# A hybrid SSM, mixture-of-experts and attention layer: dense and routing steps of the first expert stage reordered, scatters tied to TensorE's progress

## The chip, the cores and the metric

The kernel runs on one core of a Trainium2 chip. The metric is device time in microseconds (us). The core has five engines with queues of their own, which meet only at semaphores: TensorE (PE; its weight loads are shown as PEld), VectorE (DVE), ScalarE (ACT), GpSimd (POOL) and SyncE (SP), which here only issues DMAs. An engine executes its queue strictly in order: an instruction that waits holds up everything behind it.

## The reference, cut to what matters

The input `x` has 4 sequences of 512 tokens with 128 channels. Four residual blocks follow each other, each behind a layer norm:

```python
x = x + ssm(layernorm(x))          # state space layer: 64 complex states, scan over time
x = x + ffn(layernorm(x))          # 8 experts, top 2 of them per token     <- the change is here
x = x + attention(layernorm(x))    # 16 heads of 64, relative position bias
x = x + ffn(layernorm(x))          # the same experts again

def ffn(x):
    logits = x @ router_w.T
    topk_vals, topk_idx = top_k(logits, 2)
    g = sigmoid(topk_vals); g = g / (g.sum(-1) + 1e-10)
    for e in range(8):
        ge = sum(where(topk_idx == e, g, 0))
        out += ge * ((silu(x @ w_gate[e]) * (x @ w_up[e])) @ w_down[e])
```

## The kernel before, in words

The 2048 tokens are 16 tiles of 128 rows. The first expert stage handles them in two ways. The first three tiles (`ND` = 3) are computed "densely": every expert is applied to all three, and the result is added with a gate that is zero for experts that a token did not choose. The other 13 tiles are routed: group 0 is tiles 3 to 7, group 1 is tiles 8 to 15. For each group VectorE works out where each token's two copies go, GpSimd scatters the normalized rows to DRAM (`scatter_rows`, one indirect DMA per tile and choice: 10 for group 0, 16 for group 1), SyncE loads the sorted rows back (`load_sorted`, in two parts: the first four blocks, and then the rest), and TensorE works through 17 + 23 = 40 blocks of 128 sorted rows, each with one expert's weights. Blocks are taken in quads of up to four; a quad begins with `sorted_turn`, which transposes its rows.

The dense computation fills the time in which the routing is worked out. Per expert `e`:

- `dense_gate_up(e)` on TensorE: two halves, in each three matmuls for gate and three for up (each fp32 product is split in a high and a low part). A half's gate raises the semaphore `DN["g"]`, its up raises `DN["u"]`, so that step `e` takes them from 2e to 2e + 2. It needs the split weights of the expert (`GS["ws"]`) and the products of the step before (`DN["mul"]`), whose banks it reuses.
- `dense_silu(e)` on ScalarE and `dense_products(e)` on VectorE, one instruction per half.
- `dense_down(e)` on TensorE: 12 matmuls, which need both products of `e` and, from `e` = 2 on, `dense_add(e - 2)`, whose bank they reuse.
- `dense_add(e)` on VectorE: three instructions that add the gated result to `x`. They need the gates, which `dense_weights` and `dense_pick` work out.

The weights of each expert are split ahead: ScalarE copies the high part (`split_high`), GpSimd subtracts it from the original for the low part (`split_low`).

The routing of a group on VectorE and TensorE is `group_logits` (PE), `group_sum`, `group_max`, `group_index`, `group_mask` (DVE), `group_count` (PE), `group_start`, `group_slots` (DVE; the slots are what the scatter needs) and `group_blocks` (DVE). Beside it the layer norm of the tiles 8 to 15 is finished: `ln_apply` (ACT), `ln_turn` (PE, transposes into a bank), `ln_high` (ACT) and `ln_low` (DVE), for chunks 2 and 3 of four tiles.

The order of all this work is written out by hand, one list per engine. Before the change GpSimd does its eight `split_low`, then all 26 scatters back to back, each as soon as its group's slots are there. SyncE's list at this place is: load the sorted rows of group 0 once all ten scatters have landed; once the last dense down projection is done, start the bias band's first loads; load the sorted rows of group 1 once all sixteen have landed; then store the results of the quads. TensorE takes quad 0's `sorted_turn` before the last `dense_down`, quad 1's right behind block 0's gate and up, and that of quad q + 1 at the first block of quad q. Quad 5 is the first of group 1; its `sorted_turn` comes behind block 15, quad 6's behind block 17.

## Time and profile before

| | |
|---|---|
| median of 3 runs | 719.26 us (719.16 to 719.54) |
| the profiled execution | 719.54 us, of which its span is 717.2 us |
| PE busy | 682.3 us (95%) |
| DVE busy | 545.5 us (76%) |
| ACT busy | 452.9 us (63%) |
| POOL busy | 310.1 us (43%) |
| granted TensorE clock | full (9 tenths or more) in all 40 slices of the page |

The span runs from the first to the last instruction. "Busy" is the time in which an engine executes something; the matmuls are pipelined, so that two of them overlap in the record. The dense stage begins at about 48 us and its last down projection ends at about 85 us; the blocks of sorted rows follow until about 150 us, the attention until about 640 us, and the second expert stage ends the kernel.

### The profile page before, as it was taken

The page shows a single profiled execution, that of the slowest core. Times are in us where ns is not written, and L with a number is a line of the kernel's source. Part 1 is how long each engine was busy: PE and PEld are TensorE (multiplying, and loading weights), DVE is VectorE, ACT ScalarE, POOL GpSimd, SP SyncE. Part 2 cuts the span into 40 slices and gives each one's busy share as a digit, 9 for nine tenths or more (in the row PEclk, how much of TensorE's full clock was granted, in tenths as well). Part 3 has the DMA queues.
Part 4 walks back from the last instruction along what each step waited for, and adds up shares of the span by engine and source line. Part 5 has one row for each costly group of instructions (what it writes and reads, how often), then busy time and mean ns, then how long its engine had stood idle before and what let it go on. Part 6 is the DMA issues. An engine that isn't in the chain of part 4 may idle for free.

```text
span 717.2 us, 14147 instructions
## 1 busy us (share of the span) xinstructions
PE 682.3 (95%) x4304; PEld 478.0 (67%) x4304; DVE 545.5 (76%) x1710; ACT 452.9 (63%) x1102; POOL 310.1 (43%) x395
## 2 busy tenths in 40 slices
PE   4999999987999999998999998999999999999998
PEld 2578888864665755665666575666666566678886
DVE  7998745779988669797667678666979788477485
ACT  5755355557777677576767767667657768455554
POOL 1053671326764343334333434333355676514551
PEclk9999999999999999999999999999999999999999
DMA  9900562264000000000000000070003221032532
GB/s 229 314 5 23 163 191 61 71 205 152 23 16 1 2 1 1 1 1 1 1 0 1 1 1 1 1 196 1 1 12 104 74 80 53 23 93 76 131 81 60
DMA packets 52871, 44.02 MB, mean 61 GB/s; under 512 B 3344, under 2 KB 47248, under 8 KB 52800
## 3 DMA queue, kind: packets, MB, share of 16 engines
q1 hardware_dynamic: 49344, 36.03, 17.4%
q0 software_dynamic: 3456, 7.09, 3.4%
q8 instruction: 39, 0.64, 0.3%
q14 instruction: 32, 0.26, 0.1%
HBM read 26.96 MB, written 16.15 MB: 60 GB/s over the span
## 4 chain that ended last, share of the span: by engine, by line
PE 76%; DVE 16%; ACT 3%; issue 3%; POOL 0%; DMA 0%; DVEq 0%; POOLq 0%; ACTq 0%
PE psum L1178 15%; PE psum L1160 12%; PE psum L1145 12%; PE psum L308 8%; PE psum L310 6%; PE psum L309 6%; PE psum L825 6%; PE psum L1102 4%; PE psum L794 3%; DVE prob L1340 3%; ACT prob L1615 1%; PE psum L747 1%; DVE probT L1347 1%; DVE ln_stats L323 1%; PE psum L490 1%
## 5 line engine op out<-in xcount | busy, mean ns | idle before, releaser
L1756 POOL TENSOR_SCALAR prob<-prob,ones 128x512 f32<-128x512 f32 x256 | 174.5, 693 | 255.0 <-DVE ones L1326 254.5
L1615 ACT ACTIVATE prob<-prob,ones 128x512 f32<-128x512 f32 x256 | 183.6, 719 | 128.8 <-DVE ones L1340 128.8
L1340 DVE CUSTOM_DVE_ANT_0 prob<-psum,bias_band 128x512 f32<-128x512 f32 x256 | 161.6, 687 | 59.8 <-PE psum L1145 56.5
L1160 PE MATMUL psum<-ident,prob 128*128 128x128 f32 x1024 | 124.3, 273 | 2.2 <-DVE ones L1340 1.8
L1178 PE MATMUL psum<-probT,v 128*64 128x512 f32 x512 | 124.0, 605 | 0.0
L1160 PEld LDWEIGHTS psum<-ident,prob 128*128 128x128 f32 x1024 | 114.6, 140 | 12.7 <-issue 4.3
L1347 DVE COPY probT<-psum 128x512 f32<-128x512 f32 x128 | 82.1, 678 | 8.2 <-PE psum L1160 8.2
L1621 ACT COPY probT<-psum 128x512 f32<-128x512 f32 x128 | 74.0, 578 | 1.1 <-PE psum L1160 0.7
L834 ACT ACTIVATE silu_s<-psum 128x256 f32<-128x256 f32 x93 | 35.6, 383 | 56.0 <-PE psum L310 53.6
L841 DVE TENSOR_TENSOR hid_s<-silu_s,psum 128x256 f32<-128x256 f32 x93 | 38.8, 419 | 38.8 <-ACT silu_s L834 37.5
L1178 PEld LDWEIGHTS psum<-probT,v 128*64 128x64 f32 x512 | 31.0, 136 | 55.1 <-issue 54.2
L1145 PEld LDWEIGHTS psum<-qkT_hi 64*128 64x128 f32 x256 | 24.0, 184 | 54.1 <-issue 49.4
L1145 PE MATMUL psum<-qkT_hi 64*128 64x512 f32 x256 | 57.3, 444 | 0.9 <-ACT v L1632 0.6
L825 PE MATMUL psum<-ws_down,hT 128*128 x372 | 57.8, 278 | 0.0
L1145 PE MATMUL psum<-qkT_lo,qkT_hi 64*128 64x512 f32 x256 | 50.6, 391 | 0.0
L1145 PE MATMUL psum<-qkT_hi,qkT_lo 64*128 64x512 f32 x256 | 50.3, 389 | 0.0
L1354 DVE TENSOR_TENSOR qkT_lo<-psum,qkT_hi 128x512 fp32r<-128x512 f32 x64 | 44.0, 687 | 8.0 <-ACT qkT_hi L1610 7.9
L825 PEld LDWEIGHTS psum<-ws_down,hT 128*128 128x128 f32 x372 | 48.9, 191 | 1.3 <-issue 0.6
L1615 ACT ACTIVATION_READ_ACCUMULATOR prob<-prob,ones 128x1 f32 x256 | 48.3, 189 | 0.0
L308 PE MATMUL psum<-ws_hi,sortedT_hi 128*128 x93 | 43.7, 470 | 0.3
L1610 ACT CAST qkT_hi<-psum 128x512 fp32r<-128x512 f32 x64 | 37.2, 581 | 2.4 <-PE psum L310 1.5
L310 PE MATMUL psum<-ws_hi,sortedT_lo 128*128 x93 | 36.9, 396 | 0.0
(312 smaller groups left out, 1222.7 us busy)
## 6 DMA issues: line engine op xcount, KB each, us to landing
bias_band<-bias_rows SPq DMA_DIRECT2D x16, 448.0 KB, 8.3
ys<-y SPq DMA_DIRECT2D x16, 256.0 KB, 5.7
ws_down<-in_w_down SPq DMA_DIRECT2D x4, 512.0 KB, 7.7
ws_raw<-in_w_gate SPq DMA_DIRECT2D x2, 768.0 KB, 6.5
ws_raw<-in_w_up SPq DMA_DIRECT2D x2, 768.0 KB, 8.3
xs<-zero SPq DMA_DIRECT2D x1, 1472.0 KB, 11.2
xs<-x_norm SPq DMA_DIRECT2D x1, 1472.0 KB, 7.2
xs<-zero SPq DMA_DIRECT2D x1, 1088.0 KB, 8.6
```

The costliest lines, as they stand in the source:

```text
L308: nc.tensor.matmul(dst, lh, rh, start=start, stop=False)
L310: return nc.tensor.matmul(dst, ll, rh, start=False, stop=stop)
L825: last = nc.tensor.matmul(bank[y_home(i)][:, j * P:(j + 1) * P], hT[stage_of(i)][:, i % 3, h * P:(h + 1) * P], ws_down[stage_of(i)][:, bas ...
L1145: last = nc.tensor.matmul(bank[scores_home(n) + h][:, :], lq[rows, 0, q], rk[rows, 1, :], start=(i == 0), stop=(i == 2))
L1160: last = nc.tensor.transpose(bank[turned_home(n) + h][:, j * P:(j + 1) * P], prob[:, n % PROBS, h, j * P:(j + 1) * P], ident[:, :])
L1178: last = nc.tensor.matmul(bank[PV_BANK][h * DK:(h + 1) * DK, :], v[:, kt, col], probT[:, u % 2, h, kt, :], start=(kt == 0), stop=(kt == QT ...
L1340: nc.vector.tensor_tensor_reduce(out=prob[:, buf, h, :], in0=bank[scores_home(n) + h][:, :], in1=row_bias, scale=-1.0, scalar=NEG_START, o ...
L1347: nc.vector.tensor_copy(probT[:, u % 2, 1, :, qt * P:(qt + 1) * P], bank[turned_home(n) + 1][:, :].rearrange("p (k q) -> p k q", k=QT)).th ...
L1354: nc.vector.tensor_tensor(qkl[u % 2][:, i, :], bank[home][:, :], qkh[u % 2][:, i, :].bitcast(F32), ALU.subtract).then_inc(a_pl, 1)
L1615: nc.scalar.activation(prob[:, buf, h, :], prob[:, buf, h, :], ACT.Exp, bias=peak[:, buf, h:h + 1], scale=-1.0, accum_out=total[:, buf, h: ...
L1621: nc.scalar.copy(probT[:, u % 2, 0, :, qt * P:(qt + 1) * P], bank[turned_home(n)][:, :].rearrange("p (k q) -> p k q", k=QT)).then_inc(a_ea, 1)
L1756: nc.gpsimd.tensor_scalar(prob[:, buf, h, :], prob[:, buf, h, :], inv[:, buf, h:h + 1], 1.0, ALU.mult, ALU.mult).then_inc(a_n, 1)
```

## The change: orders on four engines, and waits before the scatters

On GpSimd every scatter of the first expert stage gets a wait of its own. The ten of group 0 wait for successive thirds of the dense steps on TensorE, from "expert 4, gate of the second half" to "expert 7, gate of the second half". The sixteen of group 1 wait for the end of expert 7's gate and up, for the down projections of experts 6 and 7, and then for gate and up of blocks 0 to 12, one after the other. On ScalarE the high parts of experts 4 to 7 are no longer split ahead of the layer norm but spread over the dense stage. On VectorE and TensorE the routing of group 0 (`group_count`, `group_start`, `group_slots`) moves behind the dense gates and the first dense add, and several dense and routing steps change places; two banks are exchanged.

```diff
         def blocks_first_pool(pool):
+            def third_of_step(i):
+                e, part = i // 3, i % 3
+                pool.wait_ge(DN["u" if part == 2 else "g"], 2 * e + (1 if part == 0 else 2))
+
             def rows_out():
                 for i in range(2 * tiles_of(0)):
+                    third_of_step(3 * 4 + 1 + i)
                     scatter_rows(pool, 0, i // 2, i % 2)
                 for i in range(4 * QT):
+                    if i == 0:
+                        third_of_step(3 * 7 + 2)
+                    elif i < 3:
+                        pool.wait_ge(DN["dn"], i + 6)
+                    else:
+                        pool.wait_ge(GS["gu"], i - 2)
                     scatter_rows(pool, 1, i // 2, i % 2)
...
             dense_down(pe, 1)
-            pe.wait_ge(GS["rs"], 1)
-            group_count(pe, 0, 5)
             pe.wait_ge(DN["rt"], 1)
             ln_turn(pe, 1, 2, 4)
             dense_gate_up(pe, 3)
             pe.wait_ge(LN[1]["lo"], 3)
-            ln_turn(pe, 1, 3, 4)
+            group_count(pe, 0, 4)
+            pe.wait_ge(GS["rs"], 1)
+            ln_turn(pe, 1, 3, 5)
+            dense_down(pe, 2)
             dense_gate_up(pe, 4)
-            pe.wait_ge(GS["pb"], 1)
             group_logits(pe, 1, 5)
-            dense_down(pe, 2)
             dense_down(pe, 3)
             dense_gate_up(pe, 5)
-            group_count(pe, 1, 4)
             dense_down(pe, 4)
             dense_gate_up(pe, 6)
+            pe.wait_ge(GS["pb"], 1)
+            group_count(pe, 1, 4)
             dense_down(pe, 5)
...
             nc.scalar.copy(wvh[:, :], wv[:, :]).then_inc(s_ah, 1)
-            for e in range(4, E):
-                split_high(act, 0, e)
...
+            split_high(act, 0, 4)
             dense_silu(act, 0)
             dense_silu(act, 1)
             group_exp(act, 0)
             dense_exp(act)
             dense_table(act)
+            split_high(act, 0, 5)
             ln_apply(act, 1, 2, 1)
             dense_silu(act, 2)
             ln_apply(act, 1, 3, 1)
             ln_high(act, 1, 2, 4)
+            split_high(act, 0, 6)
             dense_silu(act, 3)
-            ln_high(act, 1, 3, 4)
+            ln_high(act, 1, 3, 5)
+            split_high(act, 0, 7)
...
             dense_products(dve, 2)
-            group_start(dve, 0, 5)
-            group_slots(dve, 0)
             ln_low(dve, 1, 2, 4)
-            dense_products(dve, 3)
             dense_weights(dve)
-            ln_low(dve, 1, 3, 4)
             dense_pick(dve)
             dense_add(dve, 0)
+            dense_products(dve, 3)
+            group_start(dve, 0, 4)
+            group_slots(dve, 0)
+            ln_low(dve, 1, 3, 5)
             dense_add(dve, 1)
+            dense_products(dve, 4)
             group_sum(dve, 1, 5)
             group_max(dve, 1)
-            dense_products(dve, 4)
             group_index(dve, 1, 0, 2 * QT)
+            dense_add(dve, 2)
             group_mask(dve, 1)
-            dense_add(dve, 2)
             dense_products(dve, 5)
+            dense_add(dve, 3)
+            dense_products(dve, 6)
             group_start(dve, 1, 4)
             group_slots(dve, 1)
-            dense_add(dve, 3)
             dense_add(dve, 4)
-            dense_products(dve, 6)
             group_blocks(dve, 0)
+            dense_products(dve, 7)
             dense_add(dve, 5)
-            dense_products(dve, 7)
             dense_add(dve, 6)
```

## Rows read from the trace of the kernel before

**Rows 1.** Busy time by stretch (executed instructions in brackets), the dense steps 0 to 6.

```profile
core 0: us, PE busy (x) PEld busy (x) DVE busy (x) ACT busy (x) POOL busy (x), PEclk, DMA share, GB/s
48.20:79.40 31.20, 28.72 (x190) 26.36 (x190) 27.91 (x152) 13.74 (x29) 16.81 (x17) 1.00 0.09 29
```

**Rows 2.** The chain that ended last (start us, length us, what), around the first blocks.

```profile
85.94 0.64 PE psum L747 x4
...
89.36 0.48 PE psum L308
```

**Rows 3.** TensorE's timeline (start us, length us), from expert 7's gate to quad 0's transposes.

```profile
79.40 0.41 PE L308 MATMUL psum<-xT_hi,ws_hi 128*128 128x384 f32 x1
...
80.87 0.34 PE L310 MATMUL psum<-xT_hi,ws_lo 128*128 128x384 f32 x1
...
82.89 0.60 PE L747 MATMUL psum<-ident,sorted 128*128 128x128 f32 x4
```

**Rows 4.** GpSimd's timeline: weight subtractions, last scatters of groups 0 and 1, first gather.

```profile
43.41 10.05 POOL L738 TENSOR_TENSOR ws_lo<-ws_raw,ws_hi 128x512 fp32r<-128x512 f32 x8 [32.69 <-DVE bias_band L2174]
...
74.41 0.96 POOL L714 DMA_INDIRECT xs<-x_norm,ones  x1 [0.30 <-issue]
...
96.26 0.96 POOL L714 DMA_INDIRECT xs<-x_norm,ones  x1 [0.30 <-issue]
...
120.33 0.98 POOL L724 DMA_INDIRECT y_rows<-ys,ones  x1 [16.04 <-PE psum L310]
```

**Rows 5.** SyncE's timeline: loads of the sorted rows, issue times.

```profile
77.29 0.36 SPq L1821 DMA_DIRECT2D sorted<-xs  x1
77.69 0.51 SPq L1822 DMA_DIRECT2D sorted<-xs  x1
...
98.49 0.37 SPq L1821 DMA_DIRECT2D sorted<-xs  x1
99.07 0.79 SPq L1822 DMA_DIRECT2D sorted<-xs  x1
```

**Rows 6.** DMA issues from 50 to 120 us: size, median us from issue to landing.

```profile
sorted<-xs SPq DMA_DIRECT2D x1, 832.0 KB, 6.6
...
sorted<-xs SPq DMA_DIRECT2D x2, 256.0 KB, 2.8
...
sorted<-xs SPq DMA_DIRECT2D x1, 0.5 KB, 8.2
```

**Rows 7.** TensorE's timeline in the block stage.

```profile
101.75 0.40 PE L310 MATMUL psum<-ws_hi,sortedT_lo 128*128 x1
...
107.52 0.60 PE L747 MATMUL psum<-ident,sorted 128*128 128x128 f32 x4
...
111.50 0.60 PE L747 MATMUL psum<-ident,sorted 128*128 128x128 f32 x4
...
119.66 0.40 PE L310 MATMUL psum<-ws_hi,sortedT_lo 128*128 x1
```

**Rows 8.** VectorE's timeline in the dense stage.

```profile
60.64 0.16 DVE L652 TENSOR_SCALAR route_first<-psum 128x8 f32<-128x8 f32 x1
...
63.97 0.16 DVE L443 CAST route_dense<-route_dense 128x6 f32<-128x6 uint32 x1
...
66.84 1.84 DVE L517 SCALAR_TENSOR_TENSOR x_res<-psum,route_dense,x_res 128x128 f32<-128x128 f32 x6
68.60 0.28 DVE L600 TENSOR_REDUCE route_first<-psum 128x64 f32<-128x128 f32 x1
...
73.84 1.01 DVE L509 TENSOR_TENSOR dense_hid<-dense_silu,psum 128x384 f32<-128x384 f32 x2
```

**Rows 9.** ScalarE's timeline: the table load's last step, and chunk 2's high part.

```profile
55.96 0.20 ACT L955 ACTIVATE route_first<-iota 128x1 f32<-128x1 f32 x1
...
61.49 0.57 ACT L391 CAST xT_hi<-psum 128x512 fp32r<-128x512 f32 x1
```

**Rows 10.** VectorE's timeline: small instructions with and without GpSimd at work.

```profile
46.24 1.06 DVE L580 TENSOR_TENSOR_SCAN route_first<-iota 128x23 f32<-128x23 f32 x1
...
56.85 0.17 DVE L340 SCALAR_TENSOR_TENSOR ln_newton<-ln_rstd 128x8 f32<-128x8 f32 x1
...
58.37 0.26 DVE L633 TENSOR_TENSOR_SCAN route_first<-route_first 128x48 f32<-128x48 f32 x1
...
74.96 0.38 DVE L654 TENSOR_SCALAR route_first<-route_first 128x8 f32<-128x8 f32 x1
```

## The prediction, made before the result was known

> **What bounds the kernel now.** The page's busy shares come first: TensorE is busy for most of the span, so what counts is where it isn't, and what an edit does to its order. Busy time by stretch [rows 1] shows the edited stage: from 48.2 us, where the dense steps begin, to 79.4 TensorE is busy 28.72 of 31.20 us and VectorE 27.91. Both lists are nearly full; all that better ordering can fill on TensorE is 31.20 - 28.72 = 2.5 us. The chain of waits then shows what the stage's end hangs on [rows 2]: it runs through the transposes (L747) that open quads 0 and 1. Those need sorted rows, which come by scatter (GpSimd), landing, load (SyncE), landing. The timelines give the reserve of that path [rows 3 to 6]. The last scatter of group 0 starts at 74.41 and the load is issued at 77.29, 2.9 us later; it lands 2.8 us after its issue, at 80.1. TensorE asks for it at 82.89. The reserve is 2.8 us. The second part, issued at 77.69, lands 6.6 us later at 84.3 and is asked for at 85.94: 1.6 us in hand. Nothing now waits for it.
>
> **The waits before group 0's scatters.** The tenth waits for the gate of expert 7's second half, the ninth for the gate of its first half. Expert 7 starts at 79.40 and that last gate matmul at 80.87, 1.47 us later [rows 3]. GpSimd starts a DMA 0.67 us behind the start of the matmul it waits for: 119.66 to 120.33, the wait and the gather [rows 4, 7]. The ninth therefore starts 1.04 us before the tenth could, and its 0.96 us plus the 0.3 us between DMAs [rows 4] push the tenth to 2.4 us behind the start of expert 7's gate and up. From a last scatter to the issue of its load the two groups show 2.9 us (74.41 to 77.29) and 2.2 us (96.26 to 98.49) [rows 4, 5]; with 2.8 us of landing quad 0's rows are there 2.4 + 2.2 + 2.8 = 7.4 to 8.1 us behind expert 7's start, where today the transposes come 82.89 - 79.40 = 3.5 us behind it. Only `dense_down(6)` lies between, so nothing covers the rest: TensorE stands for 3.9 to 4.6 us, and I take 4.3. What is queued behind is `dense_down(7)`, all blocks, and with `dense_down(7)` the bias band's loads.
>
> The second part lands 7.0 us behind the first's issue (84.3 - 77.29), or 2.4 + 2.2..2.9 + 7.0 = 11.6 to 12.3 us behind expert 7's start; today its transposes come 85.94 - 79.40 = 6.5 us behind it. That stall is 5.1 to 5.8 us in all, about 1 more than the first. From these transposes a chain of high part, low part, `dense_add(7)` and two products leads to block 4 in 3.4 us (85.94 to 89.36) [rows 2], unchanged. Together 5.3 us. For less: the second part meets fewer scatters on its way and might land 0.5 us sooner.
>
> **The waits before group 1's scatters.** The last waits for block 12, whose last gate-and-up matmul starts at 101.75 [rows 7]. It would start at 102.4, its load be issued at 104.6 to 105.3, and the first part land at 107.4 to 108.1, against transposes at 107.52: 0 to 0.6 us of stall. The second part, today issued at 99.07 and landed 8.2 us later (the row prints only 0.5 KB for it) at 107.3, which is 8.8 us behind the first's issue, would land at 113.4 to 114.1, against transposes at 111.50 [rows 5 to 7]: 1.9 to 2.6 us in all. I take 2.1, with 0 (if the landing today is long only because result stores cross it) and 3.2 as ends. The fifteen before it follow the blocks' pace and delay nothing.
>
> **The new order on VectorE and TensorE.** Up to the products of expert 2, done at 60.64 [rows 8], nothing changes. Then VectorE today works out group 0's slots; after the change it goes on with `ln_low` of chunk 2, which needs ScalarE's copy, done at 61.49 + 0.57 = 62.06 [rows 9]. So it idles 1.4 us, runs `ln_low` (0.6 us) to 62.7, then weights and pick. Those take 66.84 - 63.97 less the `ln_low` between them, 2.3 us [rows 8], to 65.0; `dense_add(0)`, half of 1.84, ends at 65.9. `dense_down(2)` now sits ahead of `dense_gate_up(4)` and waits for that add, and expert 3's products come behind it. A gate and up plus a down are the 3.5 us from 79.40 to 82.89, about 2.15 and 1.35 [rows 3]. So down 2 runs to 67.3, gate and up 4 to 69.5, the logits of group 1 (today beside down 2 and 3, 1.9 us) to 71.4, down 3 to 72.75, gate and up 5 to 74.95, down 4 to 76.3. VectorE then has sum, maximum, products, index, mask and one add in the 5.24 us from 68.60 to 73.84 today [rows 8]; without the products (1.0) and starting with the logits' end at 71.4 it reaches the products of expert 5 at 75.7, so gate and up 6 starts at about 76.4. With count 1 (0.6) and down 5 behind it, expert 7 starts at 80.5 against 79.40 today: 1.1 us later. Ends: 0, if VectorE's idle 1.4 us is made good further on, and 2.2, what it loses at gate and up 5.
>
> **The splits.** ScalarE's four copies leave a stretch in which it was idle anyway; that gains nothing. In their new places they sit in idle time or before work that waits longer for VectorE: nothing either. GpSimd's subtractions follow them, and here lies a cost. GpSimd runs its eight one after the other from 43.41, 1.26 us each [rows 4]. In that time a scan of 23 columns took 1.06 us on VectorE, while one of 48 columns took 0.26 with GpSimd idle [rows 10]; it ended at 47.30, just behind the end of GpSimd's third subtraction at 47.18. VectorE's small instruction waited for GpSimd's long one. In the new order expert 5's copy starts at about 56.1 behind the step at 55.96 [rows 9], and its subtraction runs from 56.8 to 58.0: on top of the Newton steps and the shift (from 56.85, 0.17 us each [rows 10]), for which the layer norm of chunk 2, and so the chain to `dense_add(0)`, waits. Priced by the row: up to 1.2 us. Expert 6's subtraction falls on `dense_weights`, expert 7's on `dense_pick`, both in the same chain; 0 to 1.25 us each, and I take 0.6 each. Sum 2.4 us, ends 0 (should so small an instruction slip through) and 3.7, all three in full; that end would make the total 12.2 us, 731.5, and I give it 0.2 of the chances, inside the forecast's.
>
> The Trainium skill (SBUF — State Buffer, section "Who interferes with whom") says the same in general: a VectorE instruction with two inputs in SBUF and a GpSimd one that reads SBUF exclude each other for the whole of whichever began first. By that rule all three subtractions would block, and the stage would lose about 3.7 us rather than 2.4.
>
> **Sum.** 1.1 + 2.4 (expert 7 starts 3.5 later) + 5.3 + 2.1 = 10.9 us. Against the profiled execution's 719.54 us (a span of 717.2 and 2.3 around it) that is 730.4; it lies 0.3 above the median of the runs, so 730.1, and I say 730.2. After the blocks begin TensorE has no slack left: everything later shifts as it stands.
>
> **Rivals.** *Only the first stall is real* (0.27). The small instructions slip through and group 1's loads land in time: 1.1 + 5.3 = 6.4 us, less 0.5 for a quicker second part and up to 1.1 if the reordering is free: 724.1 to 725.7. For it: three of the sum's terms have no row that shows them here. Against: the 1.06 us scan, and 8.8 us of landing.
>
> *The reordering pays and the scatters cost nothing* (0.05). If the loads landed in under 1 us, or if TensorE reached quad 0 late anyway, the pacing would be free and the denser order could return the 2.5 us that TensorE idles: 716.8. It decides at expert 7's start plus 3.5 us. Against: even from the earliest instant, 1.5 us behind that start, 0.96 of issue, 1.3 until the load and 2.8 of landing give 6.5. The spaced scatters could also spare VectorE: an 8-column instruction took 0.38 us at 74.96 and ended as the scatter of 74.41 did, while such instructions mostly take 0.17 [rows 10, 4]; that is worth 0.2 us at one place.
>
> The Trainium skill (same page, section "SBUF: two separate sides") describes that too: GpSimd's writing of descriptors and VectorE's two-port modes shut each other out. By it the spacing would gain a few times 0.2 us.
>
> *The waits don't bite* (0.03): were GpSimd as late without them, the change would leave 719.3. Unpaced, though, the tenth scatter would start 9 times 1.26 us behind slots that are now ready at about 68.6 (65.9, expert 3's products and the 1.8 us of slot work that follow 60.64 today), at 80, so even this is later than today.
>
> **How the numbers follow.** Forecast, all four terms in some size (over 725.7): 0.62. First rival 0.27, between it and no change 0.03, no change 0.03, faster 0.05. The ends of the forecast: 0 + 0 + 4.6 + 0 = 4.6 us (723.9) and 2.2 + 3.7 + 5.8 + 3.2 = 14.9 us (734.2). Not all ends meet; 723.5 to 733.5 leaves out under 2 in 10. About 0.2% (1.4 us) is what a measurement of this kernel can tell from no change: faster 0.05, same 0.04, slower 0.91.
>
> **What would show it.** In the trace after: TensorE idle of some 4 us ahead of the first L747, released by a DMA, and a shorter one before the second; expert 7's gate and up starting at 80 to 84 us; idle before the transposes of quads 5 and 6; Newton steps or gate weights on VectorE of up to 1.2 us. Wrong if the first L747 follows `dense_down(6)` without a gap, if quad 6's does, or if small VectorE instructions stay at 0.17 us beside a subtraction.

## The result, and the profile after

The kernel after takes 740.67 us (median of 4, 736.40 to 741.55) against 719.40 (4 runs, 719.16 to 724.28): a ratio of 1.0265, 95% interval 1.0211 to 1.0318. The forecast was 730.2 with a range to 733.5. The direction was right, the size wrong by half: the change costs 21 us between the medians (19 by the ratio), not 11, and the time lies outside the range. The profiled execution took 736.99 us, a span of 734.7, so that it explains 17.5 of the 21 us. The longer executions of this kernel mostly had a lower mean granted clock: 0.991 at 736.99 us, 0.984 at 739.97, 0.982 at 741.55. Of the four executions of before, three lie within 0.3 us of 719.3; over the 74 executions of it that were taken in all, its mean is 721.6 us, so that some 2 of the 21 us are chance.

Laid beside the landmarks of before, the span grows here (start times on TensorE, us):

| landmark | before | after | added since the line above | forecast |
|---|---|---|---|---|
| expert 7's gate [rows 3] | 79.40 | 85.18 | 5.8 | 3.5 |
| transposes of quad 0 [rows 3] | 82.89 | 92.83 | 4.2 | 4.3 |
| transposes of quad 1 [rows 2] | 85.94 | 97.46 | 1.6 | 1.0 |
| transposes of quad 5 [rows 7] | 107.52 | 119.65 | 0.6 | up to 0.6 |
| transposes of quad 6 [rows 7] | 111.50 | 127.43 | 3.8 | 1.5 to 2.1 |
| end of the span | 717.2 | 734.7 | 1.6 | 0 |

TensorE's timeline after, at these places (start, length, instruction, in brackets the idle time before it and what ended it):

```profile
61.12 0.63 PE L381 MATMUL psum<-ident,x_norm 128*128 128x128 f32 x4 [1.79 <-ACT x_norm L374]
...
69.50 2.18 PE L490 MATMUL psum<-ws_down,dense_hid 128*128 128x128 f32 x12 [3.88 <-DVE x_res L517]
...
85.18 0.42 PE L308 MATMUL psum<-xT_hi,ws_hi 128*128 128x384 f32 x1
...
92.83 0.63 PE L747 MATMUL psum<-ident,sorted 128*128 128x128 f32 x4 [3.61 <-DMA sorted<-xs]
93.82 2.56 PE L490 MATMUL psum<-ws_down,dense_hid 128*128 128x128 f32 x12 [0.36 <-issue]
...
97.46 0.67 PE L747 MATMUL psum<-ident,sorted 128*128 128x128 f32 x4
...
119.65 0.66 PE L747 MATMUL psum<-ident,sorted 128*128 128x128 f32 x4 [0.76 <-DMA sorted<-xs]
...
123.97 0.41 PE L794 MATMUL psum<-ident,hid_s 128*128 128x128 f32 x2 [2.96 <-DVE hid_s L841]
...
127.43 1.04 PE L747 MATMUL psum<-ident,sorted 128*128 128x128 f32 x4
```

The stall ahead of quad 0 is there as forecast, 3.61 us and ended by the load. But quad 1 waits for nothing: between the two stands `dense_down(7)`, whose twelve matmuls take 2.56 us where `dense_down(6)` took 1.57. And ahead of quad 6 TensorE waits not for a load but for VectorE.

The stretches show why the same matmuls take longer (start:end, length, then busy time of PE, PEld, DVE, ACT and POOL with instruction counts; then the granted clock as a share of full, the DMA share and GB/s):

```profile
70.00:71.00 1.00, 1.00 (x8) 1.00 (x7) 0.86 (x6) 0.00 (x0) 0.00 (x0) 0.65 0.00 0
71.00:72.00 1.00, 1.00 (x6) 1.00 (x5) 0.90 (x6) 0.00 (x0) 0.00 (x0) 0.50 0.00 0
...
74.00:75.00 1.00, 1.00 (x10) 1.00 (x8) 0.39 (x2) 0.49 (x1) 0.48 (x1) 1.00 0.00 0
...
95.00:96.00 1.00, 1.00 (x7) 1.00 (x7) 0.00 (x0) 0.00 (x0) 0.00 (x0) 0.50 0.09 24
...
126.00:127.00 1.00, 1.00 (x5) 0.93 (x5) 0.19 (x1) 0.56 (x2) 0.00 (x0) 0.50 0.11 33
```

After each of the three long idle stretches (3.88, 3.61 and 2.96 us) TensorE goes on at full clock for about a microsecond (0.8 to 1.4 us), then has 0.50 of it, 1.2 GHz instead of 2.4, for 3.4 us. Each such dip takes 1.7 us off the work done. The page's 40 slices do not show it: at 18 us each they are at nine tenths or more in both kernels. The Trainium skill (TensorE: Matmul & The Clock Gate, section "HAM oscillation — how this bites in real kernels") describes this: waits that leave TensorE idle drop it to the half clock, and the work behind them pays for that too. The trace agrees here: 0.50 of the clock behind idle stretches of 2.96 to 3.88 us. Before, the dense stage was at full clock throughout [rows 1].

GpSimd's timeline after, from the second last scatter of group 0 on:

```profile
86.27 0.96 POOL L714 DMA_INDIRECT xs<-x_norm,ones  x1 [0.30 <-PE psum L310]
87.53 1.00 POOL L714 DMA_INDIRECT xs<-x_norm,ones  x1 [0.30 <-issue]
...
113.99 0.96 POOL L714 DMA_INDIRECT xs<-x_norm,ones  x1 [0.41 <-PE psum L310]
114.98 2.38 POOL L2117 TENSOR_TENSOR wv_lo<-wv_sb,wv_hi 128x1024 fp32r<-128x1024 f32 x1
117.30 4.69 POOL L2106 TENSOR_TENSOR qk_lo<-qk_f,qk_hi 128x1024 fp32r<-128x1024 f32 x2
```

and VectorE's in the stage before and beside it:

```profile
56.89 0.17 DVE L340 SCALAR_TENSOR_TENSOR ln_newton<-ln_rstd 128x8 f32<-128x8 f32 x1
...
57.49 1.20 DVE L340 SCALAR_TENSOR_TENSOR ln_newton<-ln_rstd 128x8 f32<-128x8 f32 x1
...
64.56 1.07 DVE L445 TENSOR_SCALAR route_dense<-route_dense 128x6 f32<-128x6 f32 x1
...
67.01 1.13 DVE L461 TENSOR_TENSOR route_dense<-route_dense 128x24 f32<-128x24 f32 x1
...
116.14 6.08 DVE L680 TENSOR_TENSOR route_first<-route_first 128x184 f32<-128x184 f32 x1
...
122.72 0.74 DVE L841 TENSOR_TENSOR hid_s<-silu_s,psum 128x256 f32<-128x256 f32 x2
```

The last scatter of group 0 starts 2.35 us behind expert 7's gate (2.4 forecast); its load is issued at 89.89 and lands 2.80 us later. Behind the last scatter of group 1 stand three long subtractions for the attention's weights, 7 us in one go, which ran from 97.23 before and now run from 114.98. In them falls `group_blocks(1)`, which works out which expert each block of group 1 has: its comparison L680 takes 6.08 us, to just behind the end of the third. In the kernel before it took 0.34, after GpSimd was done:

```profile
104.55 0.34 DVE L680 TENSOR_TENSOR route_first<-route_first 128x184 f32<-128x184 f32 x1
```

The products `hid_s` that TensorE waits for at 123.97 are queued behind it on VectorE.

### The profile page after: what moved, and what is told of

Read it like the earlier page. It is cut to its first block, busy times and chain, and to the rows that moved or that the text cites. A ratio compares the mean times of both kernels' runs of the same rounds, so it can differ in the third digit from the quotient of the medians.

```text
span 734.7 us, 14173 instructions
## 1 busy us (share of the span) xinstructions
PE 686.8 (93%) x4304; PEld 483.0 (66%) x4304; DVE 554.0 (75%) x1710; ACT 453.2 (62%) x1102; POOL 311.0 (42%) x395
## 4 chain that ended last, share of the span: by engine, by line
PE 74%; DVE 13%; ACT 5%; issue 4%; DMA 2%; POOL 1%; SPq 0%; DVEq 0%; POOLq 0%; ACTq 0%
PE psum L1178 15%; PE psum L1160 12%; PE psum L1145 11%; PE psum L308 7%; PE psum L825 5%; PE psum L310 5%; PE psum L309 5%; PE psum L1102 4%; DVE prob L1340 3%; PE psum L794 3%; ACT x_norm L374 2%; ACT prob L1615 1%; PE psum L747 1%; DVE probT L1347 1%; DMA ssm_par<-in_ssm_par 1%
## 5 line engine op out<-in xcount | busy, mean ns | idle before, releaser
L1178 PE MATMUL psum<-probT,v 128*64 128x512 f32 x512 | 125.6, 612 | 0.0
L738 POOL TENSOR_TENSOR ws_lo<-ws_raw,ws_hi 128x512 fp32r<-128x512 f32 x16 | 20.4, 1286 | 46.2 <-DVE bias_band L2187 32.2
L794 PE MATMUL psum<-ident,hid_s 128*128 128x128 f32 x186 | 36.1, 276 | 3.1 <-DVE hid_s L841 3.0
```

The source lines that it names most:

```text
L794: last = nc.tensor.transpose(bank[HT_BANK + i % 2][:, h * P:(h + 1) * P], s_hid[stage_of(i)][:, i % 4, h * P:(h + 1) * P], ident[:, :])
L1178: last = nc.tensor.matmul(bank[PV_BANK][h * DK:(h + 1) * DK, :], v[:, kt, col], probT[:, u % 2, h, kt, :], start=(kt == 0), stop=(kt == QT ...
```

## The experiments

The kernel before ran beside each group, with a median of 722.32 (e1 to e4), 720.63 (e5 to e8), 721.28 (e9 to e12) and 722.33 us (e13 to e15). Each ratio is to that kernel on the same chip.

**e1: only the waits, in the kernel before.** Edit: `third_of_step` and the waits of the change's `rows_out`, nothing else.

> The kernel before with nothing added but the waits before the 26 scatters. Theory (late loads, then the collision of group 1's block numbers with GpSimd's three long subtractions, and half the clock for some 4 us behind each idle stretch of 3 us or more): TensorE idle about 4 us before the transposes of quad 0 (idle there 3.6 in the changed kernel), half clock after it, loads of group 1 late by 1 to 2 us, the 184-column comparison on VectorE 3 to 6 us instead of 0.34. In sum 5.3 + 2 + 1 + 3 + 2 = 13 us over before, 730 to 734 us. Rival (the new order of the dense steps costs most, the waits little): below 725 us.

733.43 us, 1.0167 (1.0116 to 1.0218): by the ratios 12.0 of the 19 us come with the waits alone. Its trace shows the same stalls:

```profile
86.93 1.09 PE L747 MATMUL psum<-ident,sorted 128*128 128x128 f32 x4 [3.94 <-DMA sorted<-xs]
...
113.30 0.66 PE L747 MATMUL psum<-ident,sorted 128*128 128x128 f32 x4 [0.81 <-DMA sorted<-xs]
...
117.54 0.66 PE L794 MATMUL psum<-ident,hid_s 128*128 128x128 f32 x2 [2.88 <-DVE hid_s L841]
...
121.19 0.60 PE L747 MATMUL psum<-ident,sorted 128*128 128x128 f32 x4
```

Quad 0 to quad 1 is 4.2 us (3.05 before), and L680 takes 6.04 us here too: the collision belongs to the waits, not to the new order.

**e2: the change without any of the waits.**

```diff
                 for i in range(2 * tiles_of(0)):
-                    third_of_step(3 * 4 + 1 + i)
                     scatter_rows(pool, 0, i // 2, i % 2)
                 for i in range(4 * QT):
-                    if i == 0:
-                        third_of_step(3 * 7 + 2)
-                    elif i < 3:
-                        pool.wait_ge(DN["dn"], i + 6)
-                    else:
-                        pool.wait_ge(GS["gu"], i - 2)
                     scatter_rows(pool, 1, i // 2, i % 2)
```

> The changed kernel without the waits before the scatters (order and places of the splits as changed). Theory: the first two idle stretches behind the splits remain (1.8 and 3.9 us before the transposes of chunk 2 and before the dense down projection of expert 2, half clock for 4 us), expert 7's gate starts at 85 us as in the changed kernel; the scatters then run back to back and GpSimd is done with its long subtractions some 7 us earlier, before the comparison, which takes 0.34 us. 6 to 9 us over before, 725 to 728 us. Rival (the order is harmless, the waits cost all): 719 to 721 us.

727.86, 1.0079 (1.0055 to 1.0102). Order and splits cost 5.7 us and the waits, taken from the change, 13.4; with e1's 12.0 the two halves nearly add. Quad 0 still waits 0.46 us, so the scatters are a little late even unpaced. One expectation missed: L680 took 2.43 us, not 0.34 (2.37 in e8), since it began at 111.32, when the last of the long subtractions still ran; quad 6 came 4.5 us behind quad 5, 0.5 later than before.

**e3: only the splits moved, in the kernel before.** Edit: the four `split_high(act, 0, 4..7)` leave their loop and stand where the change puts them.

> The kernel before with the high parts of experts 4 to 7 split at the places of the changed kernel, nothing else. Theory (a subtraction on GpSimd holds up a small VectorE instruction with two inputs in SBUF for its whole 1.27 us, and the scatters of group 0 queue behind the subtractions): one Newton step of 1.2 us, one or two more such steps, first scatter at about 66 instead of 62.8 us, loads of group 0 late by 1 to 2 us: 2 to 4 us over before, 721 to 723.5 us. Rival (the places are free): within 0.5 us of before.

725.07, 1.0040 (1.0016 to 1.0064), 2.9 us in the median. The last Newton step took 1.19 us; the gate weights and the pick stayed at 0.17 and 0.28, since in the old order they come at other times. The late loads that were expected did not show: the last scatter of group 0 started at 79.05 instead of 74.41, and TensorE still did not wait at quad 0. A dip stands at 70 to 74 us, behind idle times of only 1.11 and 1.13 us at 59.75 and 68.16.

**e4: the change, with the long subtractions held until group 1's block numbers are done.**

```diff
             rows_out()
+            pool.wait_ge(GS["bd"], 2)
             pool.wait_ge(s_ah, 1)
```

> The changed kernel with one wait more on GpSimd: the long subtractions (value and query-key weights, 7 us together) begin only when group 1's block numbers are done. Theory: the comparison takes 0.34 instead of 6.08 us, the 2.96 us of TensorE idle behind it go or shrink to 1 (the second load lands at 124.6), and with them the half clock behind it: 3 to 5 us less than the changed kernel. Rival (group 1's load would hold TensorE up there anyway): less than 1.5 us gained, TensorE idle before quad 6's transposes, released by a DMA.

734.26, 1.0177 (1.0119 to 1.0235): by the ratios 6.3 us less than the change. L680 takes 0.34 us, and what was hidden behind it is seen: the second part of group 1's load is late by 0.65.

```profile
120.09 0.66 PE L747 MATMUL psum<-ident,sorted 128*128 128x128 f32 x4 [0.84 <-DMA sorted<-xs]
...
125.10 0.66 PE L747 MATMUL psum<-ident,sorted 128*128 128x128 f32 x4 [0.65 <-DMA sorted<-xs]
```

From quad 5 to quad 6 it is 5.0 us instead of 7.8, and 120 to 130 us shows full clock. In the change 2.5 us of the dip lie ahead of quad 6, so that of the 2.8 us some 1.3 are the dip and 1.5 the wait.

**e5: the change, with the splits where they were.**

> The changed kernel with the four high parts split where the kernel before has them, so that GpSimd's subtractions are over before the layer norm's Newton steps and the dense gates. Theory (VectorE's two-input and gate steps were held up by 1.0, 0.9 and 1.05 us): these steps take 0.17 to 0.2 us, the idle before the dense down projection of expert 2 shrinks from 3.9 to about 2 us, expert 7's gate starts 3 us earlier; if the idle is too short for the clock to fall, another 2 us. 3 to 5 us less than the changed kernel, 13 to 16 us over before. Rival (the small steps lie in slack): less than 1.5 us gained.

734.50, 1.0185 (1.0149 to 1.0221), 5.8 us less than the change by the ratios, though their intervals leave 1 to 10 open. The three small instructions are back at 0.17, 0.17 and 0.28 (two of them) us, and the wait for the gate's add shrinks from 3.88 to 2.04 us: the splits' collisions are worth 1.8 us at that point. Expert 7's gate came at 83.22, 2.0 us sooner, though this execution had entered the dense stage 0.9 us later.

**e6 and e7: the change without group 0's waits, and without group 1's.** Each takes out one half of what e2 takes out.

> The changed kernel without the waits before group 0's ten scatters; group 1's sixteen keep theirs. Theory: idle before quad 0's transposes 0.5 instead of 3.6 us and no half clock behind it (both as in the run without any wait), the comparison on VectorE still held up by 5.7 us. About 5 us less than the changed kernel, 13 to 15 us over before. Rival (each saving is taken up by the other late load): less than 2 us gained.

> The changed kernel without the waits before group 1's sixteen scatters; group 0's ten keep theirs. Theory: idle before quad 0's transposes stays at 3.6 us with half clock behind it; group 1's scatters end some 6 us earlier, the long subtractions are over by about 116 and the comparison is held up by under 1.5 us, quads 5 and 6 have no wait. About 5.5 us less than the changed kernel, 12 to 15 us over before. Rival (the band loads or the stores hold group 1's load up): idle of 1 us or more before the transposes of quad 5 or 6, released by a DMA.

e6: 732.48, 1.0152 (1.0114 to 1.0191); no long idle stretch before quad 0, which opens at 90.65, and quad 1 follows 3.6 us later instead of 4.6; L680 still 6.05 us, and quad 5 waits 1.56 us for its load. e7: 733.38, 1.0166 (1.0129 to 1.0203); 3.79 us before quad 0 stay, while L680 takes 0.34 and nothing waits at quads 5 and 6. By the ratios each half is worth 7 to 8 us, and their sum, 15, is a little over e2's 13.4.

**e8: only the new order, with splits and scatters as before.**

> Only the new order on TensorE and VectorE (with the bank exchange), splits and scatters as in the kernel before. Theory: idle of about 2 us before the dense down projection of expert 2, expert 7's gate 1 to 2 us later than before, group 0's scatters 5 to 6 us later than before, so that quad 0's transposes come about 3 us later than before: 3 to 5 us over before. Rival (the order by itself is as good or better, and the losses come from splits and waits): within 1 us of before or faster.

725.95, 1.0072 (1.0043 to 1.0101): 5.2 us for an order that I had put at 1.1. The timeline, and behind it two stretches of half a microsecond:

```profile
65.92 1.83 PE L490 MATMUL psum<-ws_down,dense_hid 128*128 128x128 f32 x12 [2.04 <-DVE x_res L517]
67.40 0.67 PE L308 MATMUL psum<-xT_hi,ws_hi 128*128 128x384 f32 x1
...
71.00 0.17 PE L593 MATMUL psum<-router_hi_lo,xT_hi 128*128 128x16 f32 x1
...
81.80 0.42 PE L308 MATMUL psum<-xT_hi,ws_hi 128*128 128x384 f32 x1
```

```profile
67.50:68.00 0.50, 0.50 (x4) 0.50 (x3) 0.47 (x3) 0.00 (x0) 0.00 (x0) 0.50 0.00 0
68.00:68.50 0.50, 0.50 (x3) 0.50 (x2) 0.43 (x4) 0.00 (x0) 0.00 (x0) 0.50 0.00 0
```

The wait is the one that I had foreseen (`dense_down(2)` ahead of gate and up 4, for the first add). Its price is not: the clock falls 1.2 us after the wait has ended, when TensorE has long been busy again, and gate and up 4 take 3.6 us (67.40 to 71.00). Expert 7's gate starts at 81.80, 2.4 us later than before: 1.7 for the dip and 0.7 for the order. This execution (723.36 us, clock 0.998) is the lowest of its seven; the others have a clock of 0.991 to 0.994.

**e9: the change, with matmuls that nobody reads in the gap before quad 0.** They write a part of a bank that is free there; each is two instructions.

```diff
                 pe.wait_ge(DN["mul"], 2 * E - 1)
+                pe.wait_ge(GS["pb"], 2)
+                for _ in range(30):
+                    nc.tensor.matmul(bank[4][:, 256:384], ident[:, :], ident[:, :], start=True, stop=True,
+                                     skip_group_check=True)
                 sorted_turn(pe, 0)
```

> The changed kernel with 30 matmuls of 128x128 (0.11 us each, 3.3 us) into an unused part of a bank, in the idle stretch before quad 0's transposes. They add nothing to the computation. Theory (the idle stretch is what brings the clock down behind it): TensorE stays at full clock behind it, the 12 matmuls of the last dense down projection take 1.5 instead of 2.6 us, quad 1's transposes follow quad 0's by 3.1 to 3.5 instead of 4.6 us; the load still lands at the same time. About 1.5 to 2 us less than the changed kernel in that stretch. Rival (the clock falls there whatever TensorE does, as it also falls inside the attention without long idle): the granted clock is 0.5 for some 3.5 us there all the same.

739.79, 1.0264 (1.0230 to 1.0299), no better than the change. The filling itself was too long: the load, issued at 91.16, landed at 94.14, and quad 0 opened only at 97.02. So the total says nothing; the rows at the gap and the clock do:

```profile
90.32 6.86 PE L1188 MATMUL psum<-ident 128*128 128x128 f32 x60
97.02 0.60 PE L747 MATMUL psum<-ident,sorted 128*128 128x128 f32 x4
97.46 1.50 PE L490 MATMUL psum<-ws_down,dense_hid 128*128 128x128 f32 x12
```

```profile
94.00:96.00 2.00, 2.00 (x20) 2.00 (x19) 0.00 (x0) 0.00 (x0) 0.00 (x0) 1.00 1.08 313
96.00:98.00 2.00, 2.00 (x20) 2.00 (x19) 0.00 (x0) 0.34 (x1) 0.00 (x0) 1.00 0.26 68
```

With TensorE kept busy through the same wait there is no dip, and `dense_down(7)` takes 1.50 us instead of 2.56. The five traces in which TensorE stands still at this place for 3.6 to 3.9 us (after, e1, e4, e5, e7) all have one. So the idleness brings it on, not the transfers, which went on beside the filling; it is one execution, and e13 fills another gap.

**e10: before, with GpSimd's subtractions 2 to 8 held until group 0's first scans are done**, to win back the 1.06 us scan of [rows 10].

```diff
-            for e in range(4):
+            split_low(pool, 0, 0)
+            pool.wait_ge(GS["rt"], 2)
+            for e in range(1, 4):
                 split_low(pool, 0, e)
```

> The kernel before, with GpSimd waiting after its first subtraction until VectorE has done the two scans that it holds up today (1.14 and 1.06 us, 0.44 and 0.2 expected). Theory (small VectorE instructions wait for a long one of GpSimd): VectorE gets to the dense products of expert 0 and the layer norm of the second half 1 us sooner, of which TensorE can use 0.3 to 0.8 us: 0.3 to 0.8 us less than before. Rival (expert 1's weights, now split later, hold TensorE up, or the layer norm lies in slack): within 0.3 us or slower.

722.33, 1.0016 (0.9991 to 1.0041): no change. The scan fell to 0.15 us and VectorE then waited 0.96 us for TensorE: that collision had lain in slack.

**e11: before, with group 0's waits five thirds of a step earlier and none for group 1**, so that they are in time: `third_of_step(3 * 4 + 1 + i - 5)`.

> The kernel before with the waits before group 0's ten scatters alone, each five thirds of a step earlier than in the changed kernel (the last waits for expert 5's up, at 73 us, instead of expert 7's gate), group 1 without. Theory (pacing costs only what the last scatter comes too late): the last scatter of group 0 starts within 1 us of the 74.4 of before, no idle before quad 0's transposes, within 0.5 us of before. Rival 1 (the waits cost in themselves): 1 us or more slower. Rival 2 (spreading frees VectorE or TensorE): 0.5 us or more faster.

721.36, 1.0014 (0.9987 to 1.0040): no change that can be told; the last scatter starts at 75.81 (74.41 before) and quad 0 opens at 83.15 without a wait. For group 0, then, the pacing costs by being late and not in itself.

**e12 and e14: before, with the long subtractions moved onto group 1's block numbers**, to price the collision alone. e12 waits for `GS["gu"]` 13, e14 for 14, ahead of `wv_lo`.

> The kernel before with the three long subtractions of GpSimd (7 us together) held back until block 12, so that they fall on the comparison of group 1's block numbers; scatters and splits as before. Theory: the comparison takes 4 to 6 us instead of 0.34, TensorE idles 2 to 3 us for the products behind it, and the clock falls behind that: 3 to 5 us over before. Rival (in the changed kernel this collision only filled time in which TensorE waited for group 1's load): under 1.5 us.

> The kernel before with the three long subtractions held back until block 13. Theory: they begin some 0.5 us ahead of the comparison of group 1's block numbers, which takes 5 to 6.5 us instead of 0.34 (all three, not one: GpSimd takes them back to back); TensorE then idles 2 to 3 us for the product behind it and has half clock behind that for 3.5 us; quad 6's transposes come 4 to 6 us later than before. Rival (the products and quads have slack for it): quad 6's transposes come less than 2 us later.

e12: 724.10, 1.0042 (1.0019 to 1.0065). It began at 102.10 and missed its aim: L680 took 0.34, only L683 behind it 1.85, and quad 6 was not late. e14: 722.83, 1.0015 (0.9990 to 1.0039): no change that can be told. It hit, and the rival was right: quad 6 came 5.3 us behind quad 5 instead of 4.0, 1.3 later and not 4 to 6, and L680 took 1.87 us and not 5 to 6.5. VectorE's rows:

```profile
105.97 1.87 DVE L680 TENSOR_TENSOR route_first<-route_first 128x184 f32<-128x184 f32 x1
107.87 0.34 DVE L682 TENSOR_REDUCE route_first<-route_first 128x23 f32<-128x184 f32 x1
108.25 1.86 DVE L683 TENSOR_SCALAR ones<-route_first 128x23 int32<-128x23 f32 x1
```

GpSimd's, beside them:

```profile
105.27 2.37 POOL L2105 TENSOR_TENSOR wv_lo<-wv_sb,wv_hi 128x1024 fp32r<-128x1024 f32 x1 [6.56 <-PE psum L310]
107.59 4.79 POOL L2093 TENSOR_TENSOR qk_lo<-qk_f,qk_hi 128x1024 fp32r<-128x1024 f32 x2
```

Here VectorE came in between two of GpSimd's subtractions; in the change, e1, e5, e6 and e9 it was kept out until the third had ended. TensorE waited 0.84 us once and no dip followed.

**e13: e8, with the gap before `dense_down(2)` filled** by 9 matmuls of e9's kind ahead of `group_count(0)`.

> The run with the new order alone, with some 2 us of matmuls of 128x128 into an unused part of a bank ahead of group 0's count, so that TensorE idles less than 0.5 us before the dense down projection of expert 2. They add nothing to the computation. Theory: with the idle gone the granted clock stays at full from 60 to 75 us, where the run without them has 0.5 for 3.5 us; that down projection still starts at the same time, expert 7's gate 1.5 to 2 us sooner: 2 us or more less than with the order alone. Rival (the clock falls for another reason, as it does at places in the attention): it falls there all the same, nothing gained.

727.59, 1.0082 (1.0054 to 1.0109), the same as e8. The filling worked where it was put: no idle before `dense_down(2)`, which took 1.58 us at 67.80 (1.83 in e8), and the clock stayed full.

```profile
66.00:68.00 2.00, 1.98 (x19) 1.77 (x18) 1.90 (x9) 0.18 (x1) 0.00 (x0) 1.00 0.00 0
70.00:72.00 2.00, 2.00 (x16) 2.00 (x15) 1.97 (x7) 0.94 (x2) 1.16 (x1) 1.00 0.00 0
90.00:92.00 2.00, 2.00 (x11) 2.00 (x11) 0.69 (x1) 0.12 (x1) 1.70 (x2) 0.50 0.87 258
```

Expert 7's gate came at 81.91, beside e8's 81.80, but gate and up 3 had started 1.9 us later in this execution (62.23 against 60.35), behind a dip at 24 to 27 us that e8's trace does not have; from there to the gate it took 19.7 us instead of 21.5, 1.8 less, as expected. Quad 0 then waited 2.73 us for its load, with a dip behind that. In the new order group 0's scatters are so late that a faster TensorE waits longer at quad 0: here its load was issued at 85.66, and in e8 at 82.69.

**e15: the change with three of its costs taken out at once**: splits as before (e5), no waits for group 0 (e6), subtractions behind the block numbers (e4).

> The changed kernel with splits as before, group 0's scatters without waits and the long subtractions behind the block numbers; what stays of the change is the new order and the pacing of group 1. Theory (causes add up): late loads of quad 5 and 6 cost 1 to 2 us over the order alone: 6 to 8 us over before, against 19 of the whole change. Rival (each undoing only uncovers the next wait): 10 us or more over before.

727.22, 1.0088 (1.0060 to 1.0116). Of the change's 2.65% this leaves 0.88%, near e2's 0.79% and e8's 0.72%. By the ratios the three together are worth 12.7 us; undone singly (e4, e5, e6) they sum to 20, more than the whole change. So they overlap, and the single figures can't be added up.

## The executions taken together

A dip in the traces of the 17 kernels here, before and after among them, is 3.4 us at half clock and takes 1.7 us off (the sum of one less the granted clock, microsecond by microsecond). Five are twice as long, 6.8 us, and four more begin in the last 2 us of a kernel. All 16 idle stretches of 2.7 us and more had one, and so had the four of 2.04 us in front of `dense_down(2)` or a block's products. It does not always wait for the work to resume: behind nine of the 16 the clock fell 0.2 to 1.4 us after TensorE was busy again, in the other seven up to 2.5 us before the stretch had ended. In e4 it was at half while TensorE executed nothing:

```profile
67.00:69.00 2.00, 0.00 (x0) 0.00 (x0) 1.93 (x6) 0.00 (x0) 0.88 (x1) 0.50 0.00 0
```

What a dip took from the work behind one of the 16 stretches was therefore 1.5 to 2.6 us. Eight dips had no idle stretch over 1.3 us in the 5 us ahead of them: four at 23.4 to 23.9 us, three at 44.6 to 44.9, and one at 69.0 (e11), where the longest idle time was 0.43 us. What brought those on is open.

The attention has stalls of its own, the same in every kernel, and there it varied. The layer norm's transposes wait 2.14 us at 331 to 349 us; that was followed by a dip in 10 of the 17 traces. After the change the one that is followed is the next of them:

```profile
462.38 0.68 PE L381 MATMUL psum<-ident,x_norm 128*128 128x128 f32 x4 [1.98 <-DVE x_norm L365]
```

and its twin in the kernel before was not:

```profile
446.32 0.63 PE L381 MATMUL psum<-ident,x_norm 128*128 128x128 f32 x4 [1.98 <-DVE x_norm L365]
```

(5 of 17.) A third stall, 1.73 us, had none in 17, and one of 1.10 us had one in 3 of 17. So an execution takes a varying number of dips, and each execution's mean clock tells about how much it lost: one less the clock, times the span. (It is a little too much where the clock was low while TensorE stood still.) Taken off, the times of one kernel draw together: 74 executions of before, 718.1 to 725.7 us, have 718.8 without the loss, standard deviation 0.6, all between 717.7 and 720.7; the seven of after, 736.4 to 742.1 us, have 727.6 to 730.4.

| kernel | mean time | lost to the clock | rest | rest against before | further loss |
|---|---|---|---|---|---|
| before (74) | 721.6 | 2.8 | 718.8 | | |
| after (7) | 739.3 | 10.6 | 728.6 | +9.8 | +7.8 |
| e1 waits alone (4) | 733.6 | 8.8 | 724.9 | +6.1 | +6.0 |
| e2 order and splits (10) | 727.6 | 4.4 | 723.3 | +4.5 | +1.6 |
| e8 order alone (7) | 726.0 | 5.2 | 720.8 | +2.0 | +2.4 |
| e3 splits alone (10) | 725.1 | 5.4 | 719.7 | +0.9 | +2.6 |
| e4 subtractions later (4) | 734.5 | 5.9 | 728.6 | +9.8 | +3.1 |
| e5 early splits (5) | 735.2 | 8.7 | 726.5 | +7.7 | +5.9 |
| e6 group 0 unpaced (4) | 732.5 | 8.6 | 723.9 | +5.1 | +5.8 |
| e7 group 1 unpaced (4) | 733.5 | 7.5 | 726.0 | +7.2 | +4.7 |
| e9 gap filled (4) | 739.6 | 8.9 | 730.7 | +11.9 | +6.1 |
| e13 order, gap filled (7) | 727.8 | 5.8 | 722.0 | +3.2 | +3.0 |
| e15 three undone (9) | 727.7 | 4.8 | 722.9 | +4.1 | +2.0 |
| e14 collision alone (10) | 723.0 | 3.2 | 719.8 | +1.0 | +0.4 |
| e12 collision missed (10) | 724.4 | 5.2 | 719.2 | +0.4 | +2.4 |
| e10 scans first (12) | 722.3 | 3.7 | 718.6 | -0.2 | +0.9 |
| e11 paced in time (10) | 722.0 | 3.8 | 718.2 | -0.6 | +1.0 |

In the rest the parts are: order 2.0, splits on top 2.5 (0.9 alone, 2.1 as the change less e5), waits 5.3 on top of both (6.1 alone). The loss follows no such sum. New stalls are new places for a dip, but e12 and e3, which put no new stall of 2 us or more before TensorE, lost 2.4 and 2.6 us more than before as well: e12's 3 us, which its stage did not show, are nearly all loss, and so is e3's. Why is open.

## Why the prediction failed, step by step

**The sentence that failed** is "After the blocks begin TensorE has no slack left: everything later shifts as it stands", and with it the unspoken step that a wait costs its own length. Every stall was priced at its idle time, with TensorE at full clock afterwards. What was summed so, 10.9 us, measured 9.8 with the loss taken off; that the two are so near is in part luck, as order and splits took 4.5 for 3.5, the waits 5.3 for 7.4, and a wait on VectorE that was not summed is among them. What was not summed is the loss, 7.8 us more than before: three dips behind the three new stalls of the stage (5.1), and the rest at places that had their dips in some executions of before too. In the profiled execution it is one dip each in the first, third, fifth and last line of the first table, with 0.4 us of the third dip in the last line. The range failed for the same cause: both its ends were sums of idle times.

**The late load of group 0** held. Each link measured what was forecast: the last scatter 2.35 us behind the gate (2.4), load issued 2.36 us after that (2.2 to 2.9), landing 2.80 (2.8), quad 0 opening 7.65 us behind the gate (7.4 to 8.1); only the idle time, 3.61, fell short of 3.9 to 4.6. The second part did not hold: it landed 5.9 us behind the first part's issue, not 7.0, so it was there at 95.8, before TensorE asked for it at 97.46. The 1 us put down for it shows as 1.6 in the table, but that is the dip's: in e9, without the dip, quad 1 follows quad 0 by 3.0 us, as before.

**The second failed sentence** is "The fifteen before it follow the blocks' pace and delay nothing". For group 1 I followed the last scatter forward to its load and not down GpSimd's queue. There stood 7 us of subtractions that nobody waited for, and what they held up was VectorE's, not GpSimd's. The mechanism was known (the 1.06 us scan, [rows 10]) and I had applied it to the splits alone. Group 1's term of 2.1 us measured 4.4: 0.6 by the load's first part as forecast (0 to 0.6), 1.0 by its second part had the subtractions been away (e4: 5.0 us between the quads against 3.98), and the remaining 2.8 by the collision, some 1.5 of it as a wait and 1.3 as the dip behind it. e4's rest in the last table is no smaller than the change's, so that over whole executions the 1.5 us of wait does not show; what e4 gained, 4.8 us in the mean, is all loss to the clock, more than the one dip explains.

**The reordering**, 1.1 us with ends 0 and 2.2, measured 2.0 with the loss taken off (0.7 up to expert 7's gate in e8's trace, the remainder behind it: its last scatters are later, and quad 0 waits 0.46 us). The wait for the first add was foreseen, its dip was not.

**The splits**, 2.4 us with an end of 3.7, measured 2.5 (e2 less e8). The three collisions are all there: 1.20, 1.07 and 1.13 us for instructions that take 0.17, 0.17 and 0.14 alone, together 2.9 more; the stall at `dense_down(2)` shrinks by 1.8 without them. By the rule of the Trainium skill (SBUF — State Buffer, section "Who interferes with whom") instructions with two inputs in SBUF block in full, and the traces agree for L340 and L461; L445 was held just so with one input. It lets the instruction that came second wait until the first one has ended; L680, which waited through two further instructions of GpSimd's in the change and through none in e14, goes beyond that.

**The signs named in advance.** The idle before quad 0, the slow small instructions and the idle before quad 5 came. The shorter idle before quad 1 did not, nor that before quad 6: the wait for VectorE ahead of it had taken its place. Expert 7's gate came at 85.18, above the 80 to 84 named.

**What stays open.** Why L680 is kept out for three instructions in the change and for one in e14, and hence what the collision would cost elsewhere. Why one stall of 2 us is followed by a dip and its twin is not, and why the clock falls at times where TensorE has hardly waited. No kernel tried was faster than the one before; e11's 0.6 us less in the rest is not confirmed by its median.

## What to carry to other kernels

Price a stall of TensorE at its idle time plus what the lower clock takes from the work behind it, here 1.5 to 2.6 us for every stall of 2.7 us or more, and some 1.7 us for half of those of about 2 us (19 of 38); and where executions differ, take the loss off by the mean clock before comparing them. When a wait is put before an instruction, walk down that engine's queue past the next thing that someone waits for, and ask of each long instruction there what it will now run beside. And tie paced work to a point early enough for its own chain (here 7.65 us from the start of the step to landed rows): the same pacing of group 0, five thirds of a step earlier, cost nothing that could be told (e11).

## What was not expected of the hardware

- The clock can fall after the idle time, when TensorE is busy again: in e8 idle until 65.92, half clock from 67.1 to 70.5. In e4 it fell within the idle stretch and stayed low for 6.8 us. Filling the gap kept it at 1.00 (e9, e13).
- The spread of one kernel's times, 718.1 to 725.7 us over 74 executions, is nearly all of it loss to the clock: without it the standard deviation is 0.6 us.
- A small instruction of VectorE's can be kept out by several long ones of GpSimd's in a row: 6.08, 6.04, 6.08, 6.05 and 6.06 us against 0.34 (after, e1, e5, e6, e9), and 1.87 in e14.
- Instructions with one tensor as input were held as well: L445 on 6 columns 1.07 us (0.17 alone), L683 on 23 columns 1.86 (0.18 alone).
